# A graph kernel's first edge walk: two spans share one scatter, odd spans fetch four rows late, positions are picked by halves of 256 nodes

## The chip, the cores and the metric

The kernel runs on one core of a Trainium2 chip. The core has five engines that run side by side and meet only at semaphores: TensorE (PE), VectorE (DVE), ScalarE (ACT), GpSimd (POOL) and SyncE (SP). Sixteen DMA engines move data between main memory (HBM) and the on-chip buffer. The metric is the device time of one launch in microseconds (us); lower is better.

## The reference, cut to what matters

Two graph layers run over 12,500 nodes with 128 features and 200,000 edges; the edges come sorted by `dst`. Only the first layer needs distances and four weighted sums:

```python
h = relu(x @ W_ft + b_ft); pos = h[:, :3]
dpos = pos[src] - pos[dst]                     # per edge
dist = norm(dpos); dist_norm = dist / max(dist)
dir_sum = sum(dpos / (dist + 1e-8))
transformed = h[src] @ W_conv + b_conv
for i in range(4):                             # four views
    v_rel = velocity_factor * minimum(dist_norm, v_obs[i])
    aberr = sqrt(1 - v_rel**2) / (1 + v_rel * dir_sum)
    agg   = segment_sum(transformed * aberr, dst)
    ...                                        # batch norm, relu, attention
# dense layers, layer norm; then layer 2:
deg = segment_sum(edge_weight, src); out = segment_sum(w * h1[dst], src)
```

`max(dist)` is needed before any weight is known, so the edges are walked twice in layer 1. Layer 2 sums by `src`, by which the edges are not sorted, so the first walk also sorts them.

## The kernel before, in words

**Spans.** The 200,000 edges are cut into 157 spans of ten columns of 128 edges (a column is a tile with one edge per partition). The loops of all engines run over spans, two to a loop pass (`chunks`, L768); each engine has its own body and its own order, and all waits are semaphore counts.

**First walk, per span.** POOL fetches the rows of the `src` nodes of the first seven columns from the node table, one indirect DMA per column (L838, `w_src_row`); these are the *early* columns. Of the other three, the *late* ones, only the three position numbers are needed now. SP stores the early rows in span order for the second walk (L799) and loads a window of 56 `dst` positions (L792). To pick positions without a fetch, PE spreads an index over all partitions by a product with the identity (L949 for `dst`, L959 for `src`, both into the PSUM tile `w_pr`), ACT makes a one-hot matrix of it in two steps, |x - p| (L891, `w_apart`) and relu(1 - |x - p|) (L895, `w_pick`, `w_pick_lo`), and PE multiplies that with the positions (L996 into `w_pd`, L1008 into `w_pg`). For late columns the one-hot runs over the node within a tile of 128 nodes, so `w_pg` holds 98 tiles x 3 numbers, of which DVE keeps one tile by a comparison (L1102, `w_masked`) and a sum (L1116, `w_late_pos`). DVE then subtracts and measures (L1120 to L1128).

**The sort, per span.** DVE marks for each edge which of 49 buckets of 256 `src` nodes it is in (L1085, `w_hot`), PE counts for each edge the earlier ones of its bucket (L968, L972, into `w_pf`), DVE keeps the count of the own bucket (L1135, L1138, `w_slot_no`) and spreads the edge's record to that slot (L1141, L1147, `w_vals`), and PE collects records by bucket (L985, `w_rec`, one row per bucket). ACT takes them out (L910, L913), DVE finds where each bucket goes on (L1161 to L1167, `place`), and POOL writes all buckets with one indirect DMA, the *scatter* (L850, 64 rows of 56 slots). The first 109 spans are *dense*: a bucket's edges follow each other closely. The last 48 are *static*: three spans share a fixed stretch of 128 slots in each bucket.

**What sets the order.** POOL's body is `gather(q); scatter(q-2)`. A gather waits for its indices (`stage_index` on ACT), for the store of the span two before, and for `measured` of the span two before. `stage_index` waits until the rows of two spans before have landed, and everything that ACT does for a span stands behind it.

**Second walk.** With the weights known, SP loads the stored rows back (L1449), POOL fetches the rows of the three late columns (L1563), DVE and ACT make weighted one-hot matrices (L1483, L1490, L1517), and PE sums each half span (L1550). Row buffers are four spans deep. Later stages (normalisation, dense layers, layer 2) are not touched by the change.

Of the kernel before, what the change touches and what calls it, by code (L numbers as in the profile page):

```python
# [4 lines left out]
P = 128  # L5
# [9 lines left out]
LATE = 3  # L15
EARLY = 2 * TPU - LATE
# [64 lines left out]

def gate(eng, sem, value, passed):

    if isinstance(value, int) and value <= 0:
        return
    eng.wait_ge(sem, value)
    eng.sem_inc(passed, 1)
# [15 lines left out]
def resnorm_gnn(nc, x, src, dst, edge_weight, W_ft, b_ft, W_conv, b_conv, velocity_factor,  # L103
# [25 lines left out]
    REGION = BLOCKED * P + DENSE + CELL + 8  # L129
# [3 lines left out]
    assert ZERO_PART * ZERO_PARTS * P == REGIONS * REGION * 2 and CELL <= WIN and NT < P  # L133

# [17 lines left out]
    with top:  # L152
# [400 lines left out]
        with ExitStack() as ctx:  # L553
# [39 lines left out]
            def _(dve):  # L593
# [28 lines left out]
                for half, bits in ((src_lo, P - 1), (src_hi, 2 ** 15 - P)):  # L622
# [58 lines left out]
        with nc.If(is_sorted()):  # L681

            with ExitStack() as ctx:
                SPT = 2 * TPU
                zeros = tensor(ctx, "w_zeros", [P, ZERO_PART])
                at_src = [tensor(ctx, f"w_at_src{h}", [P, EARLY], I32) for h in range(2)]
                src_row = [tensor(ctx, f"w_src_row{h}", [P, EARLY, ROW]) for h in range(2)]
                slots = tensor(ctx, "w_slots", [P, SPT], BF16)
# [3 lines left out]
                grid_rest = tensor(ctx, "w_grid_rest", [P, NT, 3])  # L692
                grid_parts = tensor(ctx, "w_grid_parts", [P, 3, NT, 3], BF16)
                apart = tensor(ctx, "w_apart", [P, TPU * P], BF16)
                pick = [tensor(ctx, f"w_pick{a}", [WIN, TPU * P], BF16) for a in range(2)]
                pick_lo = tensor(ctx, "w_pick_lo", [P, LATE * P], BF16)
                late_lo = tensor(ctx, "w_late_lo", [P, LATE], BF16)
                late_hi = [tensor(ctx, f"w_late_hi{h}", [P, LATE]) for h in range(2)]
                tile_start_i = tensor(ctx, "w_tile_start_i", [P, NT, 3], I32)
                tile_start = tensor(ctx, "w_tile_start", [P, NT, 3])  # L700
# [4 lines left out]
                starts_i = tensor(ctx, "w_starts_i", [REGIONS, BLOCKED], I32)  # L705
                start = tensor(ctx, "w_start", [REGIONS, NG])
                limit = tensor(ctx, "w_limit", [REGIONS, NG])
                reached = tensor(ctx, "w_reached", [REGIONS, NG + 1])
                place_at = tensor(ctx, "w_place_at", [REGIONS, 1])
                over_limit = tensor(ctx, "w_over_limit", [REGIONS, 1])  # L710
# [3 lines left out]
                neg_p = tensor(ctx, "w_neg_p", [P, 1])  # L714
                one_c = tensor(ctx, "w_one_c", [P, 1])
                masked = tensor(ctx, "w_masked", [P, LATE, NT, 3])
# [6 lines left out]
                hot_f = [tensor(ctx, f"w_hot_f{h}", [P, SPT, NB]) for h in range(2)]  # L723
                ranked = tensor(ctx, "w_ranked", [P, SPT, NB], BF16)
                slot_no = tensor(ctx, "w_slot_no", [P, SPT])
                slot_max = tensor(ctx, "w_slot_max", [P, SPT])
                slot_hot = tensor(ctx, "w_slot_hot", [P, SPT, CELL])
                vals = [tensor(ctx, f"w_vals{h}", [P, 2, SPT, CELL]) for h in range(2)]
                rec_sb = [tensor(ctx, f"w_rec_sb{h}", [REGIONS, CELL, 2]) for h in range(2)]
                rec_sign = tensor(ctx, "w_rec_sign", [NB, CELL])  # L730
                in_cell = [tensor(ctx, f"w_in_cell{h}", [REGIONS, 1]) for h in range(2)]
                at_cell = [tensor(ctx, f"w_at_cell{h}", [REGIONS, 1], I32) for h in range(2)]
                pr = bank(ctx, "w_pr", [P, 1024])
                pg = [bank(ctx, f"w_pg{a}", [P, NT, 3]) for a in range(LATE)]
# [20 lines left out]

                def outside(q):
                    return isinstance(q.c, int) and not 0 <= q.c < NG

                def turn(q):

                    return q.c // 2 if isinstance(q.c, int) else (q.c - q.h) // 2

                def chunks(eng, body):

                    for c in range(4):
                        body(Quad(c, c % 2))
                    end = (NG - 1) // 2 * 2
                    with eng.Fori(2, end // 2) as m:  # L768
                        for h in range(2):
                            body(Quad(2 * m + h, h))  # L770
# [2287 lines left out]
```

## Time and profile before

| | us |
|---|---|
| median of three runs (4360.19 to 4367.25) | 4362.94 |
| the profiled execution, its own time | 4370.33 |
| its span, first to last instruction | 4368.7 |

| stretch (us from the start of the span) | PE busy | DVE busy | ACT busy | POOL busy | PE clock granted |
|---|---|---|---|---|---|
| first walk, 400 to 1600 | 71% | 83% | 55% | 77% | 0.83 |
| second walk, 1900 to 2590 | 89% | 86% | 70% | 69% | 1.00 |

### The profile page before, as it was taken

To read this page: it belongs to the slowest core of one execution; us is meant where nothing else is said; L and a number is where in the kernel's file an instruction comes from. 1 tells how busy PE (TensorE), PEld (TensorE's weight loads), DVE (VectorE), ACT (ScalarE), POOL (GpSimd) and SP (SyncE) were. 2 spreads that over 40 slices of the span, in tenths; PEclk is the share of its full clock that TensorE was granted. 3 is DMA by queue.
4 is the path that set the end of the run, shared out by engine and by line. 5 is a ranking of instruction groups with operands and counts; after the bars stand their busy time and mean duration, and the time that the engine had idled before them with its cause. 6 is when DMAs were issued, how large, how long until landed. Compare 5 with 4: busy or idle time off the path is not lost. (4 is left out here: it accounts for less than half of the span.)

```text
span 4368.7 us, 109313 instructions
## 1 busy us (share of the span) xinstructions
PE 3386.5 (78%) x28263; PEld 2966.8 (68%) x28263; DVE 3365.1 (77%) x9801; ACT 2602.2 (60%) x6433; POOL 2912.2 (67%) x2977
## 2 busy tenths in 40 slices
PE   6467767777776777258888871888699999999998
PEld 4355555555555555258888861777599999999998
DVE  2788888888888888888888876666577777777776
ACT  3355555555555555346777750443577887888786
POOL 3577777777777777346666650177577777777775
PEclk9688888888888888679999995999799999999999
DMA  5334344344444444257888777477333333333332
GB/s 152 91 107 110 106 109 110 107 111 108 111 108 109 108 112 107 52 131 197 203 205 201 204 196 244 146 228 217 93 75 72 75 75 72 76 75 72 75 75 55
DMA packets 593526, 533.13 MB, mean 122 GB/s; under 512 B 330741, under 2 KB 488001, under 8 KB 593447
## 3 DMA queue, kind: packets, MB, share of 16 engines
q1 hardware_dynamic: 454310, 302.03, 24.8%
q0 software_dynamic: 95728, 195.53, 20.0%
q10 hardware_dynamic: 43409, 34.66, 2.5%
q8 instruction: 32, 0.52, 0.1%
q14 instruction: 47, 0.39, 0.0%
HBM read 348.87 MB, written 183.04 MB: 122 GB/s over the span
## 5 line engine op out<-in xcount | busy, mean ns | idle before, releaser
L838 POOL DMA_INDIRECT w_src_row<-node_table,w_at_src x1099 | 1101.3, 1002 | 339.6 <-issue 275.7
L2417 POOL DMA_INDIRECT edge_room<-h_table,g_at_dst x980 | 937.4, 957 | 312.7 <-issue 268.9
L1550 PE MATMUL w_pw<-w_weighed,w_row_in 128*128 128x224 f32 x3140 | 627.8, 357 | 181.5 <-ACT w_weighed L1517 114.4
L1550 PEld LDWEIGHTS w_pw<-w_weighed,w_row_in 128*128 128x128 f32 x3140 | 584.4, 191 | 224.8 <-issue 179.2
L1563 POOL DMA_INDIRECT w_row_in<-node_table,w_at_late x471 | 483.7, 1027 | 263.7 <-issue 183.1
L949 PE MATMUL w_pr<-ident_b,w_slots 128*56 128x128 bf16 x1570 | 167.2, 246 | 504.1 <-ACT w_apart L891 464.5
L949 PEld LDWEIGHTS w_pr<-ident_b,w_slots 128*56 128x56 bf16 x1570 | 108.7, 118 | 569.4 <-ACT w_apart L891 484.3
L2548 PE MATMUL g_ps<-edge_room,g_same 128*128 128x129 f32 x3920 | 481.5, 278 | 0.0
L1517 ACT ACTIVATE w_weighed<-w_put,aberr_room 128x56 f32<-128x56 f32 x1570 | 398.3, 329 | 112.7 <-DVE w_put L1483 105.6
L2548 PEld LDWEIGHTS g_ps<-edge_room,g_same 128*128 128x128 f32 x3920 | 454.3, 192 | 0.0
L2648 DVE TENSOR_TENSOR g_pick<-g_sp,g_node_f 128x1024 bf16<-128x1024 f32 x196 | 239.5, 1222 | 261.3 <-PE g_sp L2512 243.1
L2636 DVE TENSOR_SCALAR g_same<-g_iota_f,g_lo,g_record 128x256 f32<-128x256 f32 x1176 | 410.0, 416 | 7.9 <-DVE g_lo L2626 7.7
L985 PE MATMUL w_rec<-w_vals,w_hot_f 128*49 128x112 f32 x3140 | 403.5, 294 | 1.4 <-issue 1.4
L2560 PE MATMUL g_ps<-edge_room,g_win_same 128*128 128x129 f32 x3136 | 394.6, 279 | 10.8 <-ACT edge_room L2469 10.8
L1490 DVE TENSOR_TENSOR w_weighed<-w_put,aberr_room 128x280 f32<-128x280 f32 x942 | 368.0, 446 | 41.3
L985 PEld LDWEIGHTS w_rec<-w_vals,w_hot_f 128*49 128x49 f32 x3140 | 367.8, 146 | 26.9 <-issue 17.1
L1981 POOL DMA_INDIRECT early_room<-h_low,pre_at x196 | 187.4, 956 | 284.9 <-DMA h_low<-h 225.5
L2560 PEld LDWEIGHTS g_ps<-edge_room,g_win_same 128*128 128x128 f32 x3136 | 367.3, 192 | 10.9 <-issue 10.9
L891 ACT ACTIVATE w_apart<-w_pr,w_neg_p 56x640 bf16<-56x640 f32 (+1 forms) x471 | 338.6, 719 | 52.7 <-PE w_pr L959 19.6
L868 ACT COPY w_at_src<-src_i 128x7 int32 (+1 forms) x157 | 30.9, 197 | 555.6 <-DMA w_src_row<-node_table,w_at_src 522.1
L2434 ACT ACTIVATE src_lo<-g_iota_f,g_neg_lo 128x256 bf16<-128x256 f32 x784 | 334.0, 500 | 12.5 <-DVE g_in_win L2609 12.5
L2443 ACT ACTIVATE g_win_same<-src_hi,g_win_record 128x256 f32<-128x256 bf16 x784 | 334.1, 496 | 9.9
(316 smaller groups left out, 6843.9 us busy)
## 6 DMA issues: line engine op xcount, KB each, us to landing
gathered<-w_src_row SPq DMA_DIRECT2D x157, 462.0 KB
w_row_in<-gathered SPq DMA_DIRECT2D x157, 462.0 KB
aggT<-w_total SPq DMA_DIRECT2D x157, 224.0 KB
aggT<-w_zeros ACTq DMA_DIRECT2D x157, 159.5 KB
a_in<-aggT SPq DMA_DIRECT2D x50, 500.0 KB
a_again<-aggT SPq DMA_DIRECT2D x24, 1024.0 KB, 6.4
w_src_row<-node_table,w_at_src POOLq DMA_INDIRECT x1099
edge_room<-h_table,g_at_dst POOLq DMA_INDIRECT x980, 2.5
```

What stands on the lines that cost most here:

```text
L838: pool.indirect_dma_start(src_row[q.h][:, k, :], None, node_table, bass.IndirectOffsetOnAxis(ap=at_src[q.h][:, k:k + 1], axis=0),).then_in ...
L891: nc.scalar.activation(apart[0:rows_, 0:width], pr[0:rows_, 0:width], ACT.Abs, bias=neg_p[0:rows_, 0:1]).then_inc(seen, 1)
L985: last = nc.tensor.matmul(rec[0:NB, :, :], hot_f[q.h][:, t, :], vals[q.h][:, :, t, :], start=(t == 0), stop=(t == SPT - 1))
L1490: last = nc.vector.tensor_tensor(weighed[b % 4][:, :, v, :], put[b % 4][:, :, :], aberr[:, v, here].unsqueeze(2).to_broadcast([P, TPU, WIN ...
L1517: last = nc.scalar.activation(weighed[b % 4][:, k, v, :], put[b % 4][:, k, :], ACT.Copy, scale=aberr[:, v, bass.ds(u * TPU + k, 1)])
L1550: last = nc.tensor.matmul(pw[b % 4][:, :, :], row_in[s][:, b % 2 * TPU + k, 0:F], weighed[b % 4][:, k, :, :], start=(k == 0), stop=(k == T ...
L1563: pool.indirect_dma_start(row_in[s][:, EARLY + a, :], None, node_table, bass.IndirectOffsetOnAxis(ap=at_late[s][:, a:a + 1], axis=0),).the ...
L2417: pool.indirect_dma_start(h_row[r][:, j, 0:F], None, h1_table, bass.IndirectOffsetOnAxis(ap=at_dst[r][:, j:j + 1], axis=0),).then_inc(rows ...
L2443: last = nc.scalar.activation(win_same[e][:, j, :], equal[:, j, :], ACT.Copy, scale=win_record[q.h][:, r * PW + j, 1:2])
L2548: last = nc.tensor.matmul(ps[q.h][t][:, :], same[r][:, j, t * P:(t + 1) * P], rows_of(q, r, j), start=(r == 0 and j == 0), stop=False, ski ...
L2560: last = nc.tensor.matmul(ps[q.h][t][:, :], win_same[e][:, j, t * P:(t + 1) * P], win_row[e][:, j, :], start=False, stop=(r == PARTS - 1 a ...
L2636: last = nc.vector.tensor_scalar(same[r][:, j, :], iota_f[:, :], lo[r][:, j:j + 1], record[r][:, j, 1:2], ALU.is_equal, ALU.mult)
```

## The change

- **Shared scatters.** The first 96 spans of the first walk alternate: a dense one, then a static one. Their one-hot bucket matrices go to the two halves of a 128-column matrix (`w_hot_wide`), both spans add into one `w_rec`, and one scatter of 128 rows writes both. The other 61 dense spans are as before, one scatter each. The class `Span` carries the numbers.
- **Four late columns** in chunks with an odd number, three in the others: early rows are seven and six in turn, in both walks.
- **Late positions by halves.** `w_pg` is picked against tiles of 256 nodes, each in two halves of 128, so ACT makes two distances per late column and PE six products of 147 columns instead of three of 294; DVE masks 147 numbers per column instead of 294.
- **Spreads in three banks.** `w_pr` becomes three tiles: columns 0 to 3, 4 to 7, then the late ones, then 8 and 9 in the first tile again. PE spreads for the next span before it goes on, and picks for the whole span after.
- **Own slot by a maximum.** The counting matrix has 4096 on its diagonal, so the largest count is that of the own bucket: one reduction from PSUM (L1242 in the changed file) in place of a product, a sum and a running maximum.
- **Order.** POOL issues three gathers, then the scatter of three spans before, then the other gathers. DVE marks the buckets of the next span after ranking, and places two spans later.

```diff
-LATE = 3
-EARLY = 2 * TPU - LATE
+LATES = (3, 4)
+LATE = max(LATES)
+EARLY = 2 * TPU - min(LATES)
+OWN = 4096.0
...
+                def in_pairs(i, j):
+                    d, other = j // 2, FIRST_BLOCKED if j % 2 else 0
+                    first = early_of(other)
+                    rows = TWO * i + TWO * ((d + 1) // 2) + ((d + 1) % 2) * first
+                    return (4 * i + j, 2 * i + (d + other), SPT - early_of(d + other), 2 * i + d, rows,
+                            2 * i + d, True)
...
                     def body(q):
-                        gather(q)
-                        scatter(q.back(2))
+                        gather(q, range(0, 3))
+                        scatter(q.back(3))
+                        gather(q, range(3, q.early))
...
+                    def find_late(q, at):
+                        m = q.late * P
+                        act.wait_ge(spread, at + 1)
+                        after(act, pick_ready, at)
+                        for i in range(2):
+                            last = nc.scalar.activation(apart[:, i * m:(i + 1) * m], pr[2][:, 0:m], ACT.Abs,
+                                                        bias=neg_p[i][:, 0:1])
...
                     def body(q):
                         stage_index(q.back(-1))
                         if not outside(q):
-                            find(q, 0, pick[0], WIN, TPU * P, picked, q.c)
-                            find(q, 1, pick[1], WIN, TPU * P, picked, q.c)
+                            find_slots(q, 4 * q.n, 0, 4, pr[0])
+                            find_slots(q, 4 * q.n + 1, 4, 4, pr[1])
                         stage_slots(q.back(-1))
+                        if not outside(q):
+                            find_late(q, 4 * q.n + 2)
+                            find_slots(q, 4 * q.n + 3, 8, 2, pr[0])
                         cast_hot(q)
...
+                            to, which = (rec[:, :, :], hot_wide) if q.paired else (rec[0:NB, :, :], hot_thin)
+                            last = nc.tensor.matmul(to, which[q.h][:, t, :], vals[q.h][:, :, t, :],
+                                                    start=(opens and t == 0),
+                                                    stop=(closes(q) and t == SPT - 1),
...
-                        nc.vector.tensor_tensor(ranked[:, :, :], pf[:, :, :], hot[q.h][:, :, :],
-                                                ALU.mult).then_inc(ranked_ready, 1)
...
-                        chain.link(nc.vector.tensor_reduce(slot_no[:, :], ranked[:, :, :], axis=AX.X,
-                                                           op=ALU.add))
-                        nc.vector.tensor_tensor(slot_max[:, :], slot_max[:, :], slot_no[:, :], ALU.max)
+                        nc.vector.tensor_reduce(slot_no[:, tiles(q)], pf[:, :, :], axis=AX.X,
+                                                op=ALU.max).then_inc(ranked_ready, 1)
...
                     def gather(g, i, s):
                         gate(pool, late_staged[s], i + 1, pool_passed)
                         gate(pool, unit_summed, 2 * (g - ALL + 1), pool_passed)
-                        for a in range(LATE):
+                        for a in range(LATES[s % 2]):
```

On POOL, inside the loop of the first walk before (a `w_src_row` row is a gather, a `sorted_table` row the scatter, `x7` that it is issued seven times):

```order
L86 REGISTER_ALU
L838 DMA w_src_row<-node_table,w_at_src 128x132 x7
L86 ISA
L850 DMA sorted_table<-w_rec_sb,w_at_cell 331776x2
L86 REGISTER_ALU
```

and the first three spans of a loop pass now, of four that a pass has in the paired part:

```order
L896 DMA w_src_row<-node_table,w_at_src 128x132 x3
L100 REGISTER_ALU
L100 ISA
L909 DMA sorted_table<-w_rec_sb,w_at_cell 334848x2
L896 DMA w_src_row<-node_table,w_at_src 128x132 x4
L100 REGISTER_ALU
L896 DMA w_src_row<-node_table,w_at_src 128x132 x6
L100 REGISTER_ALU
L100 ISA
L896 DMA w_src_row<-node_table,w_at_src 128x132 x3
```

One scatter stands for two spans, inside the gathers of the first, and a span has seven gathers or six.

On PE, one span before, with its neighbours (`w_pr` rows are spreads, `w_rec` records, `w_pd` and `w_pg` positions):

```order
L972 MATMUL w_pf<-w_hot,w_ones_b 128x49
L959 MATMUL w_pr<-ident_b,w_late_lo 128x128 x3
L985 MATMUL w_rec<-w_vals,w_hot_f 49x112 x10
L996 MATMUL w_pd<-w_win_parts,w_pick 128x9 x10
L1008 MATMUL w_pg<-w_grid_parts,w_pick_lo 128x294 x9
L949 MATMUL w_pr<-ident_b,w_slots 56x128 x10
L968 MATMUL w_pf<-w_hot,w_before_b 128x490
```

and now:

```order
L1054 MATMUL w_pf<-w_hot,w_ones_b 128x49
L1070 MATMUL w_rec<-w_vals,w_hot_wide 128x112 x10
L1030 MATMUL w_pr<-ident_b,w_slots 56x128 x2
L1083 MATMUL w_pd<-w_win_parts,w_pick 128x9 x10
L1030 MATMUL w_pr<-ident_b,w_slots 56x128 x8
L1096 MATMUL w_pg<-w_grid_parts,w_pick_lo 128x147 x18
L1041 MATMUL w_pr<-ident_b,w_late_lo 128x128 x4
L1050 MATMUL w_pf<-w_hot,w_before_b 128x490
```

The spreads of the next span moved ahead of the late picks and of the count; two of this span's ten stand behind the record.

On DVE, from the end of the measuring to the next span before:

```order
L1128 TENSOR_REDUCE edge_room<-w_dpos 128x10
L1135 TENSOR_TENSOR w_ranked<-w_pf,w_hot 128x490
L1138 TENSOR_REDUCE w_slot_no<-w_ranked 128x10
L1140 TENSOR_TENSOR w_slot_max<-w_slot_max,w_slot_no 128x10
L1141 TENSOR_TENSOR w_slot_hot<-count_f,w_slot_no 128x560
L1147 TENSOR_TENSOR w_vals<-w_slot_hot,w_pair 128x560 x2
L1161 TENSOR_TENSOR w_place_at<-w_reached,w_start 64x1
L1164 TENSOR_SCALAR w_at_cell<-w_place_at 64x1
L1167 TENSOR_TENSOR w_reached<-w_place_at,w_in_cell 64x1
L1085 TENSOR_TENSOR w_hot<-w_hi_iota,w_bucket 128x490
```

and now:

```order
L1235 TENSOR_REDUCE edge_room<-w_dpos 128x10
L1242 TENSOR_REDUCE w_slot_no<-w_pf 128x10
L1245 TENSOR_TENSOR w_slot_hot<-w_cell_iota,w_slot_no 128x560
L1251 TENSOR_TENSOR w_vals<-w_slot_hot,w_pair 128x560 x2
L1192 TENSOR_TENSOR w_hot<-w_hi_iota,w_bucket 128x490
L1266 TENSOR_TENSOR w_place_at<-w_reached,w_start 128x1
L1269 TENSOR_SCALAR w_at_cell<-w_place_at 128x1
L1272 TENSOR_TENSOR w_reached<-w_place_at,w_in_cell 128x1
```

Two instructions are gone, the mark stands ahead of the placing, and the last three rows are issued in every second span only while spans are paired.

## Rows read from the trace of the kernel before

**Rows 1.** Page, part 1: the span.

```profile
span 4368.7 us, 109313 instructions
```

**Rows 2.** Windows: stretch, length, busy us (instructions) by engine, granted clock, DMA share, GB/s.

```profile
400.00:1600.00 1200.00, 853.78 (x7094) 632.86 (x7095) 1000.06 (x2755) 660.30 (x1607) 920.41 (x918) 0.83 0.41 109
1900.00:2590.00 690.00, 613.95 (x3083) 571.85 (x3083) 594.69 (x1539) 483.65 (x1845) 476.69 (x464) 1.00 0.80 201
```

**Rows 3.** Timeline of POOL, first walk: start, us, engine, line, names, [idle before].

```profile
168.92 0.94 POOL L838 DMA_INDIRECT w_src_row<-node_table,w_at_src  x1 [3.79 <-DVE edge_room L1128]
...
1790.79 0.95 POOL L838 DMA_INDIRECT w_src_row<-node_table,w_at_src  x1 [0.30 <-issue]
```

**Rows 4.** Groups by form, POOL, 400 to 1600: count, busy, mean ns, idle before.

```profile
L838 POOL DMA_INDIRECT w_src_row<-node_table,w_at_src x803 | 800.3, 997 | 244.8 <-issue 198.8 <-DMA sorted_table<-w_rec_sb,w_at_cell 27.1 <-DVE edge_room L1128 15.6
L850 POOL DMA_INDIRECT sorted_table<-w_rec_sb,w_at_cell x115 | 120.6, 1048 | 35.0 <-issue 28.6 <-DVE w_at_cell L1164 6.4
```

**Rows 5.** Timeline of DVE around 815 us.

```profile
808.85 0.73 DVE L1085 TENSOR_TENSOR w_hot<-w_hi_iota,w_bucket 128x490 bf16<-128x490 bf16 x1
...
815.38 0.67 DVE L1135 TENSOR_TENSOR w_ranked<-w_pf,w_hot 128x490 bf16<-128x490 f32 x1 [1.09 <-PE w_pf L972]
...
820.06 0.67 DVE L1085 TENSOR_TENSOR w_hot<-w_hi_iota,w_bucket 128x490 bf16<-128x490 bf16 x1 [0.58 <-issue]
```

**Rows 6.** Groups by form, DVE, 400 to 1600.

```profile
L1102 DVE SCALAR_TENSOR_TENSOR w_masked<-w_tile_start,w_late_hi,w_pg 128x294 f32<-128x294 f32 x345 | 159.1, 517 | 0.0
L1116 DVE TENSOR_REDUCE w_late_pos<-w_masked 128x9 f32<-128x882 f32 x115 | 151.8, 1320 | 0.0
...
L1135 DVE TENSOR_TENSOR w_ranked<-w_pf,w_hot 128x490 bf16<-128x490 f32 x115 | 76.6, 666 | 67.7 <-PE w_pf L972 66.0 <-issue 1.4
L1138 DVE TENSOR_REDUCE w_slot_no<-w_ranked 128x10 f32<-128x490 bf16 x115 | 76.4, 664 | 3.9
```

**Rows 7.** Timeline of ACT, one span from its index copy on.

```profile
811.52 0.20 ACT L868 COPY w_at_src<-src_i 128x7 int32 x1 [3.43 <-DMA w_src_row<-node_table,w_at_src]
811.67 0.79 ACT L891 ACTIVATE w_apart<-w_pr,w_neg_p 56x640 bf16<-56x640 f32 x1
812.49 0.83 ACT L895 ACTIVATE w_pick<-w_apart,w_one_c 56x640 bf16<-56x640 bf16 x1
813.42 0.79 ACT L891 ACTIVATE w_apart<-w_pr,w_neg_p 56x640 bf16<-56x640 f32 x1
...
815.70 0.58 ACT L891 ACTIVATE w_apart<-w_pr,w_neg_p 128x384 bf16<-128x384 f32 x1
```

**Rows 8.** Timeline of PE late in the first walk, merged: a slow span, a fast one.

```profile
1773.18 0.73 PE L949 MATMUL w_pr<-ident_b,w_slots 128*56 128x128 bf16 x5 [3.62 <-ACT w_apart L891]
...
1776.53 3.22 PE L985 MATMUL w_rec<-w_vals,w_hot_f 128*49 128x112 f32 x20
...
1782.69 0.44 PE L949 MATMUL w_pr<-ident_b,w_slots 128*56 128x128 bf16 x5 [0.97 <-ACT w_apart L891]
...
1784.69 2.12 PE L985 MATMUL w_rec<-w_vals,w_hot_f 128*49 128x112 f32 x20
...
1787.08 1.31 PE L1008 MATMUL w_pg<-w_grid_parts,w_pick_lo 128*128 128x294 bf16 x9
```

**Rows 9.** Windows of those two spans, columns as in group 2.

```profile
1773.20:1779.60 6.40, 6.40 (x38) 4.97 (x38) 4.63 (x12) 4.37 (x9) 4.77 (x5) 0.56 0.42 121
1782.70:1788.40 5.70, 5.68 (x57) 4.30 (x57) 5.46 (x15) 4.36 (x9) 4.33 (x5) 1.00 0.56 151
```

**Rows 10.** Page, part 5: products whose weights have 128 columns in f32.

```profile
L2548 PE MATMUL g_ps<-edge_room,g_same 128*128 128x129 f32 x3920 | 481.5, 278 | 0.0
```

**Rows 11.** Groups by form, POOL, second walk (1891 to 2590).

```profile
L1563 POOL DMA_INDIRECT w_row_in<-node_table,w_at_late x471 | 483.7, 1027 | 263.7 <-issue 183.1 <-ACT w_at_late L1507 42.9 <-PE w_pw L1550 37.7
```

**Rows 12.** Timeline of POOL, the first gather of the second walk.

```profile
1891.09 1.19 POOL L1563 DMA_INDIRECT w_row_in<-node_table,w_at_late  x1 [48.42 <-issue]
```

**Rows 13.** Timeline of PE, the last sum of the second walk.

```profile
2597.15 4.02 PE L1550 MATMUL w_pw<-w_weighed,w_row_in 128*128 128x224 f32 x20 [0.96 <-DVE w_total L1475]
```

More of the change, by code:

```diff
@@ L79, in back, with __init__ @@
         return Quad(self.c - lag, (self.h - lag) % 2)
+class Span:
+    def __init__(self, make, j):
+        self.make, self.j, self.h = make, j, j % 2
+        self.n, self.chunk, self.late, self.turn, self.rows, self.nth, self.paired = make(j)
+        self.early = 2 * TPU - self.late
+    def back(self, lag):
+        return Span(self.make, self.j - lag)
 def gate(eng, sem, value, passed):
@@ L754, in resnorm_gnn, with early_of @@
                 block = ctx.enter_context(nc.Block())
-                def outside(q):
[L757 to L766, printed above, removed]
-                    end = (NG - 1) // 2 * 2
-                    with eng.Fori(2, end // 2) as m:
-                        for h in range(2):
-                            body(Quad(2 * m + h, h))
-                    for c in range(end, NG + 2):
-                        body(Quad(c, c % 2))
+                def early_of(chunk):
+                    return SPT - LATES[chunk % 2]
@@ L866, in stage_index @@
                             return
-                        after(act, rows_in[q.h], 16 * EARLY * turn(q))
-                        nc.scalar.copy(at_src[q.h][:, :], src_i[:, early_tiles(q)])\
+                        if not (isinstance(q.n, int) and q.n < 2):
+                            act.wait_ge(rows_in[q.h], 16 * q.back(2).rows)
+                        nc.scalar.copy(at_src[q.h][:, 0:q.early], src_i[:, early_tiles(q)])\
                             .then_inc(index_ready, 1)
@@ new lines, in pick_late @@
+                        after(pe, masked_ready, q.n)
+                        for a in range(q.late):
+                            for i in range(2):
+                                for j in range(3):
+                                    at = i * q.late * P + a * P
+                                    last = nc.tensor.matmul(
+                                        pg[a // 2][:, a % 2, :, :].rearrange("p c t -> p (c t)"),
+                                        pick_lo[:, at:at + P],
+                                        grid_parts[:, j, i, :, :].rearrange("p c t -> p (c t)"),
+                                        start=(i == 0 and j == 0), stop=(i == 1 and j == 2))
+                            if a % 2 == 1 or a == q.late - 1:
+                                last.then_inc(grid_picked, 1)
@@ L1051, in _ @@
+                    chain.link(last)
                     chain.link(nc.vector.tensor_copy(tile_start[:, :, :], tile_start_i[:, :, :]))
```

445 lines of the change are left out of this document (256 added, 189 removed).

## The prediction

> **What bounds the kernel now.** I read the page's span [rows 1], then the windows of both walks [rows 2], then what stood before each engine's work, stage by stage. By busy time DVE leads in the first walk: 1000 of 1200 us against POOL's 920 [rows 2]. That is misleading. POOL's groups there are 803 gathers, busy 800.3 and idle 244.8, and 115 scatters, busy 120.6 and idle 35.0 [rows 4]. The four numbers add up to 1200.7: POOL has no other time. The idle is 0.30 us ahead of every instruction, even where the row names a releaser (244.8 / 803 = 0.305), so POOL never waits. A gather costs 1045.1 / 803 = 1.301 us, a scatter 155.6 / 115 = 1.353. Seven and one make 10.46 us per span. From the third span's first gather, at 168.92, to the end of the last, at 1791.74, 155 spans take 1622.8 us, 10.47 each [rows 3]. So POOL sets the pace.
>
> DVE stands close behind. It starts marks at 808.85 and 820.06, 11.21 us apart, of which 1.09 are a wait for PE and 0.58 the loop's branch, paid every second span [rows 5]; 11.21 - 1.09 - 0.58 leaves 9.54, and with half a branch 9.8 us per span. A change that shortened POOL alone would gain 0.6 us per span and then stand on DVE. PE and ACT wait: ACT 3.43 us ahead of its index copy for landed rows, PE 3.62 us behind ACT [rows 7, 8].
>
> In the second walk POOL does 471 gathers: busy 483.7, idle 263.7, of which 48.4 lie before the walk [rows 11, 12]. That is 699 us in 157 spans; 141 of the idle are the 0.30 us, so 625 us are work (1.327 each) and 74 are waiting, 0.47 us per span. The walk lasts from 1891.09 to 2601.17, 710 us [rows 12, 13]. POOL has a tenth of slack there.
>
> **The change, part by part.**
>
> *POOL, first walk.* Even chunks (79) keep seven gathers, odd ones (78) have six: 78 gathers fewer. 96 spans share 48 scatters: 48 fewer. At the mean prices the saving is 78 x 1.301 + 48 x 1.353 = 166 us. A removed instruction might have been an unhindered one: 0.95 + 0.30 = 1.25 [rows 3]; then it is 126 x 1.25 = 157. I take 161. Per span POOL then needs 6.5 x 1.301 + 0.5 x 1.353 = 9.13 us in pairs and 9.81 in the 61 single spans. The scatter has 128 rows instead of 64. The trace has none like it, but a gather of 128 rows is no dearer than a scatter of 64 (997 against 1048 ns [rows 4]); bounds are 0 and +0.3 us, a quarter on a scatter, for 48 of them, 15 us; I take 0.
>
> A mean gather is 0.05 us above the 0.95 of the undisturbed one [rows 3, 4]. The Trainium skill, SBUF — State Buffer, "The single rule", says that DVE and GpSimd share one port pair, and that a VectorE instruction with two SBUF inputs holds up a GpSimd one that reads SBUF until it ends. By that rule the hold-ups belong to DVE's slot and value products, which every span keeps, so they don't shrink with the gathers; the sum would then be the 157 and not the 166.
>
> *DVE must stay below 9.13.* Gone: the product (0.67) [rows 6] and a small maximum, with gaps 0.8. The reduction now reads PSUM in f32; a sum over 490 costs 0.66 [rows 6], and I keep that. The masks go from three of 294 to 3.5 of 147. One costs 0.517; halving its width saves between nothing and half, so 3.5 x 0.26 to 3.5 x 0.517 against 1.55 now, -0.6 to +0.3; I take -0.3, nearer to the saving, since the two sums show that DVE's time goes mostly by the count of numbers (1.32 for 882, 0.66 for 490) [rows 6]. The sum of 882 numbers at 1.32 [rows 6] becomes one of 515, contiguous: in proportion 0.77, -0.55. Placing halves in pairs, -0.25. Together 9.8 - 0.8 - 0.3 - 0.55 - 0.25 = 7.9 us, and 8.1 in singles (8.7 with the worst mask). DVE stops being the second bound.
>
> *ACT grows.* The step from one 640-column pair to the next is 813.42 - 811.67 = 1.75 us; Abs over 640 is 0.79 and over 384 0.58, so 0.82 ns a column [rows 7]. Pairs of 512 cost 1.75 - 2 x 128 x 0.82 ns = 1.54, the pair of 256 1.12. A late step has two Abs and a Relu twice as wide: for three columns 2 x 0.58 + (0.83 + 128 x 0.82 ns) + 0.1 = 2.2, for four 2.6. With the index copy 0.15, the cast 0.6 and the copies, outputs and DMA issue at 0.8, a span is 0.15 + 2 x 1.54 + 1.12 + 2.4 + 0.6 + 0.8 = 8.15 us. It was covered by the 3.43 us of waiting [rows 7]; 1.0 of it stays in pairs.
>
> *PE.* A fast span takes, from its second spread to the end of its late picks, 1788.39 - 1782.69 = 5.7 us, and with the first spread (0.44) 6.1 [rows 8]. Late picks grow from 9 x 294 = 2646 columns to 21 x 147 = 3087: 1.31 x 1.17 = 1.53. Weights of the record are 128 columns wide instead of 49; a product with such weights over 129 columns takes 481.5 / 3920 = 0.123 us [rows 10], 20 take 2.46 against 2.12 at most. So 6.7 us. The new order makes one ring: positions, spreads, late picks, late spread, count, record, the last two spreads (6.7 together), then ACT's last pair (1.1), then positions again: 7.8 us plus waits passed on, below 9.13.
>
> *What is late next.* With 7.9, 8.15 and 7.8 below 9.13, POOL keeps the pace. Its own waits: a gather needs `measured` of two spans before. Counted from the landing that lets ACT start on that span, ACT takes 6.7 us to its last pick (8.15 without cast, copies and outputs), PE 0.4 + 0.8 + 1.5 to the last late pick, DVE some 3 to mask, sum and measure: 12.5. The gather in question starts nearly two spans, some 16 us, behind that landing, so the wait is covered with 4 us to spare. The scatter stands three spans back now, behind three gathers, and is covered by more. What a stalled scatter would hold is the rest of that span's gathers, and behind them ACT's next index copy.
>
> *Ends.* The position table is split in two halves (eight small instructions for four) and a few constants are added while DVE idles; +2 us, bounds 0 and +5.
>
> *Second walk.* 78 gathers more: 549 x 1.327 = 728.5 us of POOL work in a walk of 710. POOL becomes its bound. Ends: if the 1.25 of the unhindered gather held, 549 x 1.25 = 686 would fit, +0; if all 0.47 us of waiting stayed, (728.5 + 74) - 699 = +103. The waits named are for ACT's index copy and PE's sum [rows 11], which a slower POOL meets earlier, so most go; behind the last gather stand a landing and the rest of a sum, some 5 us: 728.5 + 5 - 710 = +24. With a quarter of the waits left I take +32.
>
> Sum: -161 + 2 + 32 = -127 us. The profiled execution took 4370.33, so 4243; the median lies 7.4 lower at 4362.94, and the prediction for the median is **4236**.
>
> **The rivals.**
> *A, a chain instead of POOL.* ACT at 8.15 and the ring at 7.8 leave a microsecond. If PE is slow for part of each span, or waits on DVE add up, pairs run at 9.8 like the singles: (10.47 - 9.8) x 155 = -104, net -70: 4293. For it: four engines within 15%; slow PE spans exist now. Against: a longer span has less idle before it.
> *B, PE at its low clock, slower.* A span after 3.62 us of idle ran at a granted 0.56, near the 1.2 GHz level; one after 0.97 us at 1.00 [rows 8, 9]. From the second spread to the end of the record they take 1779.75 - 1773.18 = 6.57 and 1786.81 - 1782.69 = 4.12: a factor of 1.6. If the new order lets PE fall low and stay there, the ring is 6.7 x 1.6 + 1.1 = 11.8 us: (11.8 - 10.47) x 155 = +206, +34 of the rest: 4603. It decides, as a loss, from a ring of 10.25 us on. Against: a ring that long leaves PE next to no idle time, and idle time is what stood ahead of the slow span. The Trainium skill, TensorE: Matmul & The Clock Gate, "What's actually happening", says that activity releases the throttle; by that a full ring would cure itself, and the trace, fast where little idle lay ahead, agrees.
> *C, the second walk stands on its four-gather spans.* If fours and threes don't even out over the four buffers, each span costs 4 x 1.327 = 5.31 against 4.52: +124, net -35: 4328. Against: POOL may run spans ahead.
> *D, more gain.* Fewer hold-ups and no loss in the second walk: -166 alone, 4197.
> That the saving is not there at all would need POOL to have waited before; its rows leave no room.
>
> **How the numbers follow.** Forecast 0.62 (its own range 4205 to 4268), A 0.20, C 0.06, D 0.08, B 0.04. The range, 4195 to 4300, takes in D, A and the bounds of the second walk up to +95, and leaves out C and B and some of A. 0.2% is 9 us, what the three runs' spread lets one tell. Only B is slower: 0.04; within 0.2%: 0.02 (the far end of A); faster: 0.94.
>
> **What would show it.** POOL's groups in the first walk: 1021 gathers and 109 scatters, still with 0.30 us ahead of each and no named wait; spans at 9.1 in pairs, 9.8 after; ACT waiting for rows about 1 us. In the second walk POOL without waits, spans at 4.65. Wrong: POOL waiting on `measured` or `cell_ready` (A), a granted clock below 0.7 with spans beyond 10 (B), second-walk spans above 5 (C).

## The result, and the profile after

The changed kernel takes 4227.43 us (4226.45 to 4232.98) against 4365.09 for the kernel before in the same comparison: ratio 0.9688, 95% interval 0.9672 to 0.9705. On a second chip the gain was smaller, since the kernel before ran faster there: 4221.53 against 4332.85, ratio 0.9747 (0.9733 to 0.9760). There is no trace of the kernel before from that chip, so where its 32 us lie is open; everything below that compares before and after in stages is from the first pair of traces.

The span and the engines' sums, from the page of after:

```profile
span 4231.4 us, 113593 instructions
...
PE 3339.0 (79%) x30222; PEld 3086.3 (73%) x30222; DVE 3104.4 (73%) x9431; ACT 2820.5 (67%) x6760; POOL 2866.4 (68%) x2930
```

The span fell by 137.3 us from [rows 1]. Windows of the three stretches that answer to [rows 2] (first walk in pairs, in singles, second walk; columns as there):

```profile
200.00:1000.00 800.00, 622.22 (x6464) 545.59 (x6465) 602.37 (x1820) 612.07 (x1344) 613.79 (x607) 0.89 0.42 116
1100.00:1620.00 520.00, 376.73 (x3946) 328.41 (x3946) 377.44 (x1196) 383.40 (x900) 398.96 (x398) 0.85 0.40 109
1745.00:2460.00 715.00, 618.41 (x3099) 582.31 (x3098) 598.62 (x1549) 487.18 (x1856) 550.16 (x541) 0.99 0.79 195
```

DVE no longer leads: 75% of the paired stretch, from 83% before. PE's granted clock rose from 0.83 to 0.89.

POOL's groups by form in the paired stretch (200 to 1000), where a scatter has 128 rows, then in the singles (1100 to 1620), where it has 64; they answer to [rows 4]:

```profile
L896 POOL DMA_INDIRECT w_src_row<-node_table,w_at_src x564 | 572.1, 1014 | 172.1 <-issue 154.4 <-DVE w_at_cell L1269 9.2 <-DMA gathered<-w_src_row 3.0
L909 POOL DMA_INDIRECT sorted_table<-w_rec_sb,w_at_cell x43 | 42.6, 990 | 14.4 <-issue 14.4
...
L896 POOL DMA_INDIRECT w_src_row<-node_table,w_at_src x345 | 352.1, 1020 | 105.2 <-issue 90.0 <-DVE w_at_cell L1269 9.5 <-DMA gathered<-w_src_row 2.7
L909 POOL DMA_INDIRECT sorted_table<-w_rec_sb,w_at_cell x53 | 48.9, 923 | 16.2 <-issue 16.2
```

Idle is still 0.305 us ahead of each gather, so POOL waits for nothing and sets the pace: (572.1 + 172.1 + 42.6 + 14.4) / 87 spans = 9.21 us in pairs, 522.4 / 53 = 9.86 in singles. A mean gather became dearer, 1014 to 1020 ns against 997, and a scatter became cheaper: the one of 128 rows takes 990 ns, 0.07 us more than the one of 64 in the singles (923), but less than the 1048 that 64 rows took before.

Four places on POOL's and PE's timelines of after give the stages: the first gather of the third span, the last gather of the walk, the first of the second walk, the last sum:

```profile
165.59 1.51 POOL L896 DMA_INDIRECT w_src_row<-node_table,w_at_src  x1 [6.68 <-DVE edge_room L1235]
...
1631.37 0.94 POOL L896 DMA_INDIRECT w_src_row<-node_table,w_at_src  x1 [0.30 <-DVE w_at_cell L1269]
...
1734.49 1.19 POOL L1676 DMA_INDIRECT w_row_in<-node_table,w_at_late  x1 [48.13 <-ACT w_at_late L1619]
...
2464.82 1.40 PE L1663 MATMUL w_pw<-w_weighed,w_row_in 128*128 128x224 f32 x6 [0.78 <-DMA w_row_in<-node_table,w_at_late]
```

Against [rows 3, 12, 13], in us:

| stretch | before | after | difference |
|---|---|---|---|
| start to third span's first gather | 168.9 | 165.6 | -3.3 |
| 155 spans of the first walk | 1622.8 | 1466.7 | -156.1 |
| last gather to the second walk | 99.4 | 102.2 | +2.8 |
| second walk, first gather to last sum | 710.1 | 731.7 | +21.6 |
| the rest | 1767.5 | 1765.2 | -2.3 |

The first row isn't the change's: the first gather came 4.2 us earlier in after, and another copy of the old walk (the fourth experiment) had it at 140.33 instead of 143.78 too. The 155 spans are the whole gain, and the second walk gave 14% of it back. One trace fixes such a stretch to some 8 us only: the fourth experiment's kernel, as fast as the one before, took 1615.1 for the 155 spans, and a second trace of after took 1460.1.

The second walk's POOL group (1736 to 2460, so without the wait ahead of the walk), answering to [rows 11], and the wait of PE that came in its place (waits view: total, times, longest):

```profile
L1676 POOL DMA_INDIRECT w_row_in<-node_table,w_at_late x548 | 557.0, 1017 | 167.0 <-issue 149.3 <-PE w_pw L1663 10.7 <-ACT w_at_late L1619 7.0
```

```profile
PE w_pw L1663 <- DMA w_row_in<-node_table,w_at_late: 86.4, 72, 2.6
```

POOL lost its 74 us of waiting, and PE, which before named no wait for late rows from 1900 to 2590, now waits for them: the two have changed places.

The engines that had to stay below POOL, by their groups from 200 to 1000: first DVE (the masks and what they wait for, the slot's reduction, the sums of four and of three late units), then ACT, then PE.

```profile
L1210 DVE SCALAR_TENSOR_TENSOR w_masked<-w_tile_start,w_late_hi,w_pg 128x147 f32<-128x147 f32 x305 | 98.0, 365 | 127.9 <-PE w_pg L1096 123.6
...
L1242 DVE TENSOR_REDUCE w_slot_no<-w_pf 128x490 f32 x86 | 57.5, 668 | 3.3 <-PE w_pf L1054 1.1
L1224 DVE TENSOR_REDUCE w_late_pos<-w_masked 128x12 f32<-128x588 f32 x44 | 33.2, 755 | 0.0
L1224 DVE TENSOR_REDUCE w_late_pos<-w_masked 128x9 f32<-128x441 f32 x43 | 25.9, 603 | 0.0
```

```profile
L930 ACT COPY w_at_src<-src_i 128x6 int32 x42 | 8.3, 197 | 94.4 <-DMA w_src_row<-node_table,w_at_src 94.4
```

```profile
L1070 PE MATMUL w_rec<-w_vals,w_hot_wide 128*128 128x112 f32 x1722 | 212.5, 278 | 0.0
L1083 PE MATMUL w_pd<-w_win_parts,w_pick 56*128 56x9 bf16 x870 | 35.5, 165 | 179.6 <-ACT w_pick L956 179.6
```

DVE waits 1.5 us a span for the late picks, PE 2.1 for ACT's picks, and ACT 94.4 us in 87 spans for landed rows (10.7 more ahead of the copies of seven): all three have room.

### The profile page after: what moved, and what is told of

Its sections match the earlier page's. It is cut to its first block and busy times, and to the rows that moved or that the text cites. A ratio compares the mean times of both kernels' runs of the same rounds, so it can differ in the third digit from the quotient of the medians.

```text
span 4231.4 us, 113593 instructions
## 1 busy us (share of the span) xinstructions
PE 3339.0 (79%) x30222; PEld 3086.3 (73%) x30222; DVE 3104.4 (73%) x9431; ACT 2820.5 (67%) x6760; POOL 2866.4 (68%) x2930
## 5 line engine op out<-in xcount | busy, mean ns | idle before, releaser
L896 POOL DMA_INDIRECT w_src_row<-node_table,w_at_src x1021 | 1039.5, 1018 | 318.6 <-issue 274.5
L1676 POOL DMA_INDIRECT w_row_in<-node_table,w_at_late x549 | 558.2, 1017 | 215.2 <-issue 149.3
L952 ACT ACTIVATE w_apart<-w_pr,w_neg_p 56x512 bf16<-56x512 f32 (+1 forms) x471 | 287.9, 611 | 103.1 <-PE w_pr L1030 77.9
L1210 DVE SCALAR_TENSOR_TENSOR w_masked<-w_tile_start,w_late_hi,w_pg 128x147 f32<-128x147 f32 x549 | 175.5, 365 | 245.5 <-PE w_pg L1096 240.0
L1083 PE MATMUL w_pd<-w_win_parts,w_pick 56*128 56x9 bf16 x1570 | 64.3, 165 | 360.6 <-ACT w_pick L956 355.5
L1083 PEld LDWEIGHTS w_pd<-w_win_parts,w_pick 56*128 56x128 bf16 x1570 | 50.4, 96 | 386.1 <-ACT w_pick L956 386.1
L2639 PE MATMUL g_pw<-g_held_part,g_pick 128*128 128x128 bf16 x4704 | 296.6, 220 | 38.4 <-DVE g_pick L2761 28.6
L1096 PE MATMUL w_pg<-w_grid_parts,w_pick_lo 128*128 128x147 bf16 x3294 | 326.6, 273 | 0.0
```

What stands on the lines that cost most here:

```text
L896: pool.indirect_dma_start(src_row[q.h][:, k, :], None, node_table, bass.IndirectOffsetOnAxis(ap=at_src[q.h][:, k:k + 1], axis=0),).then_in ...
L1676: pool.indirect_dma_start(row_in[s][:, 2 * TPU - LATES[s % 2] + a, :], None, node_table, bass.IndirectOffsetOnAxis(ap=at_late[s][:, a:a + ...
L2639: last = nc.tensor.matmul(pw[e][:, j, :], pick[e][:, j, i, :], held_part[k][:, r * PW + j, i, :], start=(i == 0 and k == 0), stop=(i == BL ...
```

## The experiments

Each ran beside the kernel before on its chip. The edits are shown in short, some of them as pseudo-code. Stage figures are read from each trace as in the table above; sums of POOL's work are over its timeline in the 155 spans.

**1. Three late units in every span.**

```diff
-LATES = (3, 4)
+LATES = (3, 3)
```

> The changed kernel with three late columns in every chunk, so seven gathers per span in the first walk and three in the second. If POOL's instructions set the pace of both walks: 78 gathers more in the first walk at 1.32 us, +103 us there; the second walk goes back from 4.65 to about 4.5 us per span, -22; together about 4308 us against 4227. If instead the lighter DVE pass and PE's new order brought the gain, and the gathers had room: nothing in the first walk, -22 in the second, about 4205.

Measured: 4296.99 us, ratio 0.9852 (0.9835 to 0.9868). The 155 spans took 1553.5 us, 86.8 more than after; the second walk 708.0, 23.7 less. So POOL's count decides in the first walk, but each of the 77 gathers more in these spans is worth 1.13 us and not the 1.32 expected: a mean gather took 1002 ns in them, in after 1016. The second walk falls by little, since other work ends last in it.

**2. Four late units in every span.**

```diff
-LATES = (3, 4)
+LATES = (4, 4)
```

> The changed kernel with four late columns in every chunk: six gathers per span in the first walk, four in the second. If POOL still sets the pace: 79 gathers fewer in the first walk, 8.6 us per span in pairs and 9.2 in singles, -104; the second walk has 628 gathers x 1.317 = 827 us of POOL work, +100; together within 15 us of 4227. If a chain through ACT (8.35 us by my sum) and PE is as long as POOL's pass already: first walk gains at most 30, second walk +100, about 4297.

Measured: 4230.87 us, ratio 0.9692 (0.9676 to 0.9708), the same as after. The 155 spans took 1362.2 us, 104.5 less, and the second walk 835.8, 104.1 more. A gather is worth 1.34 us in the first walk (78 fewer in these spans) and 1.32 in the second (79 more): with 3.5 a span the second walk already stands on POOL, and with 3 (experiment 1) it did not.

**3. The shared scatter undone alone.**

```diff
-    rec_sb[e][cells(q), :, :]  # one scatter of 128 rows
+    for z in range(2 if q.paired else 1):  # two of 64, the second by at_high
+        rec_sb[e][half, :, :]
```

> The changed kernel with the shared scatter undone alone: in the paired spans the 128 rows are written by two scatters of 64 rows, one after the other (DVE computes the second half's places with one more small instruction every second span). If POOL sets the pace: 48 scatters more at 1.23 to 1.33 us, +59 to +64 us, about 4289. If the sharing brought nothing: 4227.

Measured: 4282.63 us, ratio 0.9820 (0.9803 to 0.9836): 55 us more. The 155 spans took 1508.7, 42 more, and that is the whole distance of the two profiled executions (spans 4272.4 and 4231.4); the profiled one was the fastest of its runs, that of after the slowest. The 48 scatters more cost POOL 43.5 us of work and 14.4 of gaps, 57.9 where 59 to 64 were expected, but its gathers came 15.9 us cheaper (1000 ns each, not 1016). Experiments 1 and 3 together account for 125 of the 138 us by the medians, and for 99 of the 137 between the traces (1's span is 4289.0).

**4. In the kernel before, the own slot by a maximum.**

```diff
-    ranked = pf * hot; slot_no = sum(ranked); slot_max = max(slot_max, slot_no)
+    slot_no[:, tiles(q)] = max(pf)   # 4096 on the diagonal of before_b
```

> The kernel before with one part of the change alone: the own slot by a maximum over counts with 4096 on the diagonal, which takes 0.8 us per span off DVE and nothing off POOL. If POOL set the pace before: the same within 10 us of 4365, DVE waiting more. If DVE (9.8 us per span by my sum, against POOL's 10.47) was the real bound or shared it: up to 0.8 x 157 = 125 us less, about 4240 to 4320.

Measured: 4363.32 us, ratio 1.0008 (0.9998 to 1.0018). 0.8 us of DVE's work a span gone moved nothing. DVE just waits longer, by its groups from 400 to 1600: ahead of the same reduction (67.7 of idle before, [rows 6]), and above all ahead of the placing. Two groups of this run, then the placing in the kernel before:

```profile
L1142 DVE TENSOR_REDUCE w_slot_no<-w_pf 128x490 f32 x116 | 77.5, 668 | 92.4 <-PE w_pf L978 90.3 <-issue 1.9
L1165 DVE TENSOR_TENSOR w_place_at<-w_reached,w_start 64x1 f32 x115 | 17.4, 151 | 66.8 <-ACT w_rec_sign L919 66.3
...
L1161 DVE TENSOR_TENSOR w_place_at<-w_reached,w_start 64x1 f32 x114 | 16.7, 147 | 14.5 <-ACT w_rec_sign L913 14.5
```

**5. In the kernel after, that edit undone alone.**

```diff
-    slot_no[:, tiles(q)] = max(pf)
+    ranked = pf * hot; slot_no = sum(ranked); slot_max = max(slot_max, slot_no)
```

> The kernel after, with the own slot found as before the change (a product with the marks over 490 elements, then a sum, and a running maximum) and no weight of 4096 on the diagonal: this one edit undone alone. It gives VectorE about 0.5 us a span, from SBUF and PSUM inputs. Theory, that POOL bounds the first walk and VectorE has 1.2 us a span to spare: the time stays within 15 us of 4227. Rival, that VectorE's work was what the change had to make room for: 157 spans by 0.3 to 0.6 us more, 4275 to 4320.

Measured: 4230.35 us, ratio 0.9760 (0.9745 to 0.9775); the kernel after had 4227.43 and 4221.53 on its two chips (0.9747 on the second), and the intervals overlap, so no loss is shown. The 155 spans took 1465.5, as in after. DVE's wait for the late picks, 127.9 us from 200 to 1000 in after, shrank to 67.5 and paid for it. DVE has room.

**6. What makes a gather dear: the slot product left out.** A gather on POOL's timeline of after is 0.94 or 0.95 us, or it is longer. The longer ones start while DVE is at a product of two SBUF tables: of the 563 gathers that start from 200 to 1000, 135 do so during a slot or a value product and take 1.22 us on average, the other 428 take 0.948. POOL, then DVE, from 599 to 620 us (`x2` are two products in a row):

```profile
599.72 1.37 POOL L896 DMA_INDIRECT w_src_row<-node_table,w_at_src  x1 [0.31 <-issue]
601.40 0.95 POOL L896 DMA_INDIRECT w_src_row<-node_table,w_at_src  x1 [0.30 <-issue]
...
606.41 1.07 POOL L896 DMA_INDIRECT w_src_row<-node_table,w_at_src  x1 [0.31 <-issue]
607.79 1.22 POOL L896 DMA_INDIRECT w_src_row<-node_table,w_at_src  x1 [0.30 <-issue]
...
619.39 1.49 POOL L896 DMA_INDIRECT w_src_row<-node_table,w_at_src  x1 [0.30 <-issue]
```

```profile
599.53 1.39 DVE L1251 TENSOR_TENSOR w_vals<-w_slot_hot,w_pair 128x560 f32<-128x560 f32 x2
...
605.93 0.74 DVE L1245 TENSOR_TENSOR w_slot_hot<-w_cell_iota,w_slot_no 128x560 f32<-128x560 f32 x1
606.79 1.39 DVE L1251 TENSOR_TENSOR w_vals<-w_slot_hot,w_pair 128x560 f32<-128x560 f32 x2
...
619.31 1.39 DVE L1251 TENSOR_TENSOR w_vals<-w_slot_hot,w_pair 128x560 f32<-128x560 f32 x2
```

```diff
-    slot_hot = (cell_iota == slot_no)
+    # slot_hot stays zero
```

> The kernel after, without VectorE's product that marks each edge's own slot (560 elements a span, in-place of it a table of zeros, so that the sorted records are all zeros). Theory, that VectorE's products of two SBUF tables hold up POOL while it writes a gather's descriptors: the mean gather of the first walk falls from 1.018 us to 0.95 to 0.98, a pair of spans by 0.5 to 0.9 us of POOL, the 155 spans by 45 to 70 us, the time to 4160 to 4185. Rival, that a gather of the first walk takes about 1 us whatever VectorE does, or is slowed by something else: the mean gather stays within 0.01 us of 1.018 and the time within 12 us of 4227.

Measured: the 155 spans took 1444.7 us, 22 less than the first trace of after and 15 less than its second (1460.1, experiment 8), with a mean gather of 995 ns. The direction is the theory's, the size a third of it, and the mean gather stayed above the 0.98 that it allowed. (The whole took 4927.54 us, ratio 1.1358 with 1.1339 to 1.1377: with the records all zeros, what lies behind the second walk took 2508.6 us and not 1765. Only the first walk is read from it.)

**7. The own slots in PSUM**, so that this product has one SBUF input and is done all the same; and with four late units in every span.

```diff
-    pf = bank(ctx, "w_pf", [P, SPT, NB]);  slot_no in SBUF
+    pf_bank = bank(ctx, "w_pf", [P, SPT * NB + SPT]);  slot_no = pf_bank[:, SPT * NB:]
```

> The kernel after, with each span's ten own slots kept beside the prefix counts in PSUM, so that the product that marks the slots has one input in SBUF and not two; its running maximum is taken by one more VectorE instruction of ten elements a partition. All else is as after. Theory of the two SBUF inputs: the hold-up by this one product goes, the 155 spans lose 30 to 65 us, the time comes to 4165 to 4200. Rival (a hold-up that goes by VectorE's output into SBUF or does not exist): within 12 us of 4227.

> As slot_psum, with four late units in every span (the table of late units is 4, 4). With four and four the kernel after gave 4231, the first walk 104 us less and the second 104 us more. If the first walk is bound by POOL's gathers alone, slot_psum takes here 27 to 58 us of its 1362 too (twelve gathers a pair, not thirteen), and the time comes to 4170 to 4205. If another engine then bounds it (VectorE works some 7.9 us of a span of 8.8), the first walk loses under 20 us, and the time comes to 4210 to 4232.

Measured: 4212.98 us, ratio 0.9717 (0.9704 to 0.9731), and 4216.41 with fours, ratio 0.9725 (0.9712 to 0.9739). The first time lies between the ranges of theory and rival, in neither; experiment 8 repeats it beside the kernel after. The 155 spans took 1444.3 us: to have one input in PSUM is worth just what leaving the product out was worth (1444.7). With fours they took 1352.7, only 9.5 below experiment 2. The second reading on record for that holds: at 8.7 us a span other engines stand just behind POOL. Its gathers came 16.6 us cheaper in these spans, but its gaps grew by 6.8; the idle put down to `measured` (L1237, L1235 in experiment 2) rose from 12.9 to 16.9 us in the stretch 200 to 1000.

**8. After again, the own slots in PSUM again, and on top of that both value products**, on one chip, since chips differ.

```diff
+    pair_now (PSUM) = copy of pair[:, 0, tiles(q)]
-    vals[:, w] = slot_hot * pair[:, w, tiles(q)]
+    vals[:, 0] = slot_hot * pair_now;  slot_no = copy of pair[:, 1, tiles(q)];  vals[:, 1] = slot_hot * slot_no
```

> The kernel after, unchanged, on the same chip as the two that follow, because the kernel before was 30 us apart between the chips of the earlier comparisons (4365 and 4335). Expected 4220 to 4235 whatever the theory; what counts is its distance to the other two.

> The own slots in PSUM, as slot_psum, now beside the kernel after on one chip. In the traces its 155 spans were 22 us shorter than the kernel's after (1444.3 against 1466.7), its gathers 27 ns shorter. Theory (the product of two SBUF tables holds up POOL's descriptors): 15 to 25 us below after_again. Rival (the 22 us were the chip): within 5 us of it.

> As slot_psum, and the two products of slots and edge vectors (560 elements each, the largest pieces of VectorE's span at 0.74 us) also get their second input from PSUM, by two copies of ten elements a span. Theory of the two SBUF inputs: the 560-element mark gave 22 us for one product; these two give 20 to 45 us more, so 35 to 70 us below after_again, unless VectorE (about 8.5 us a span with the copies, against POOL's 9.3) comes to bound it, which keeps the gain above zero but under 20. Rival (only a product that writes right behind a read of PSUM holds POOL up, or nothing is left to win): within 8 us of slot_psum_again.

Measured: 4221.53, 4209.63 and 4185.34 us; ratios 0.9747 (0.9733 to 0.9760), 0.9712 (0.9699 to 0.9726) and 0.9659 (0.9646 to 0.9672). The 155 spans took 1460.1, 1444.6 and 1418.3 us. So 12 us for the first product, 3 short of what was expected, and 24 for the other two. POOL's gathers from 200 to 1000, one line for each of the three kernels in that order:

```profile
L896 POOL DMA_INDIRECT w_src_row<-node_table,w_at_src x565 | 572.0, 1012 | 173.4 <-issue 154.9 <-DVE w_at_cell L1269 9.4 <-DVE edge_room L1235 4.8
```

```profile
L898 POOL DMA_INDIRECT w_src_row<-node_table,w_at_src x573 | 566.8, 989 | 175.2 <-issue 157.9 <-DVE w_at_cell L1272 7.3 <-DVE edge_room L1237 5.4
```

```profile
L899 POOL DMA_INDIRECT w_src_row<-node_table,w_at_src x582 | 560.8, 964 | 179.8 <-issue 164.0 <-DVE w_at_cell L1275 5.5 <-DVE edge_room L1238 5.4
```

On the timelines of the last, gathers that lie on the changed products keep their 0.94, and the one that starts on the mark of the next span, still a product of two SBUF tables, is held (POOL, then DVE):

```profile
605.90 0.94 POOL L899 DMA_INDIRECT w_src_row<-node_table,w_at_src  x1 [0.30 <-issue]
607.15 1.43 POOL L899 DMA_INDIRECT w_src_row<-node_table,w_at_src  x1 [0.30 <-issue]
608.88 0.94 POOL L899 DMA_INDIRECT w_src_row<-node_table,w_at_src  x1 [0.30 <-issue]
```

```profile
605.79 0.74 DVE L1255 TENSOR_TENSOR w_vals<-w_slot_hot,w_pf 128x560 f32<-128x560 f32 x1
606.45 0.73 DVE L1258 TENSOR_TENSOR w_vals<-w_slot_hot,w_pf 128x560 f32<-128x560 f32 x1
607.09 0.67 DVE L1195 TENSOR_TENSOR w_hot<-w_hi_iota,w_bucket 128x490 bf16<-128x490 bf16 x1
```

That mark shows how the hold works. From 200 to 1000, gathers that start 0.05 us into it take 1.43 us, at 0.30 us 1.18, at 0.44 us 1.05, and from 0.58 us on 0.94; those that start before it, be it by 0.02 us, take 0.94 as well. The held ones all end some 0.81 us after the mark's end. So a gather is held for what is left of a product that has already begun, and a product that begins later doesn't hold it.

**9. The same in the second walk: the best version.**

```diff
+    near (PSUM) = copies of slot and aberr for the span
-    put = (count_f == slot[:, here]);  weighed = put * aberr[:, v, here]
+    put = (count_f == near[:, 0, at]);  weighed = put * near[:, v + 1, at]
```

> As vals_psum, and in the second walk VectorE's four products of a unit (280 elements each, the mark of the slots and three weighed views) take their small input from PSUM, by two copies a span. Theory of the two SBUF inputs: the second walk's gathers fall from 1.018 us to about 0.96 us, POOL's 3.5 a span from 4.65 to some 4.4 us, and the walk ends at the floor that TensorE showed with three late units a span (708 us): 15 to 24 us off the 731 of vals_psum, the time at 0.960 to 0.963 of the kernel before. Rival (VectorE, at 85% of that walk and given two copies and a wait a span, comes to bound it): the walk takes 725 to 745 us and the time stays at 0.965 to 0.970.

Measured: 4145.04 us, ratio 0.9560 (0.9547 to 0.9573), beyond the theory's 0.960. The second walk took 692.4 us, 39.0 less than the 731.4 of vals_psum; its gathers from 1750 to 2380 there and here, one line for each (of 499 that start in it here, one is longer than 0.96 us):

```profile
L1682 POOL DMA_INDIRECT w_row_in<-node_table,w_at_late x477 | 485.2, 1017 | 145.4 <-issue 128.0 <-PE w_pw L1669 10.1 <-ACT w_at_late L1625 7.3
```

```profile
L1691 POOL DMA_INDIRECT w_row_in<-node_table,w_at_late x500 | 471.9, 944 | 152.4 <-issue 131.9 <-PE w_pw L1678 11.6 <-ACT w_at_late L1634 8.8
```

The 708 us of experiment 1 weren't TensorE's floor: with three late units PE waits there for the early rows (46.2 of 61.6 us from 1850 to 2400), of which every second span has one more to load.

## Why the prediction was right, and where its sizes were off

**The mechanism held.** The forecast was 4236 us, measured were 4227.43. POOL set the pace before and after; of the range's other cases none came. A needed pairs at 9.8: they ran at 9.21. B needed a low clock: 0.89. C needed 5.31 us a span in the second walk: it took 4.66. D needed fewer hold-ups and no loss in the second walk: a gather was held longer, and the walk lost 21.6. In the span the sum was -127 and became -137.3.

**First walk, -161 predicted, -156.1 measured.** The term was a middle between 157, the price of unhindered gathers, and 166, the mean price. DVE's products stayed while the gathers went, the mean gather rose from 997 to 1014 ns, and pairs took 9.21, not 9.13. The Trainium skill, SBUF — State Buffer, "Who interferes with whom" (the single rule), says that a VectorE instruction with two SBUF inputs contends with a GpSimd instruction that reads SBUF. The trace agrees with the page, and experiments 6 to 9 show the cause: with one input of these products in PSUM the mean falls to 964 ns in the first walk and 944 in the second.

That the measured number lies next to the 157 is in part luck. Over the 155 spans the gathers together came to 59 us above 0.945 us each before and to 71 in after, so the hold-ups did not stay but grew by some 13 us. The mean scatter fell from 1043 to 958 ns, a gain of 9 us that the prediction did not have. The two all but cancel, and in a second trace of after (experiment 8) the hold-ups were 63 us.

**DVE at 7.9 us.** 9.21 less the 1.5 of waiting for late picks leaves 7.7. Masks: 3.5 x 0.365 = 1.28 against 1.55, -0.27 where -0.3 was taken; the late sum (0.755 + 0.603) / 2 = 0.68 for 0.77; the slot's reduction 0.668 for 0.66. That DVE would now wait for PE's late picks was not foreseen; it costs nothing, as experiment 5 shows by filling half of that wait.

**ACT and PE.** ACT keeps (94.4 + 10.7) / 87 = 1.2 us of its wait, where 1.0 was predicted. The record with 128 columns of weights takes 20 x 212.5 / 1722 = 2.47 us, the bound that was taken. The ring of 7.8 stayed below POOL: PE still waits 2.1 us a span for ACT's picks.

**Second walk, +32 predicted, +21.6 measured: the mis-sized term.** The floor of +24 was the right figure: 549 gathers at the old price and 5 us behind them, 733.5, against 731.7. The quarter of POOL's waits that was added on top did not stay, since POOL is never early any more. Experiments 1 and 2 bracket it: 4.51 us a span with three gathers, where POOL waits, and 5.32 with four, all of it POOL's.

**Ends, +2 predicted.** The start of the first walk took 0.9 us more (25.1 to 26.0 from the first gather to the third span's, with a wait of 6.68 against 3.79). Left out of the sum was the closing maximum, which now runs over all 1570 slot numbers; but it is not what made the +2.8 between the walks. DVE waits behind it, as before (6.71 us there), for the next stage to begin. Its group from 1630 to 1740, then DVE's timeline:

```profile
L1288 DVE TENSOR_REDUCE crowd<-w_slot_no 128x1 f32<-128x1570 f32 x1 | 1.8, 1789 | 0.0
...
1647.38 0.06 DVE L286 MEMSET edge_room<- 64x5 f32 x1 [8.44 <-PEq L181]
```

Experiment 5, without that maximum over 1570, took 103.4 us between the walks where after took 102.2, and experiment 4, with it, 99.2 where the kernel before took 99.4. The stretch goes with the late columns, 99.0 us with threes (experiment 1) and 105.8 with fours (experiment 2); what ends last in it is open.

**What each part was worth.** The odd spans' fourth late unit 58 to 70 us net (experiment 1), the shared scatter 41 to 55 (experiment 3), by traces and by medians. The own slot by a maximum was worth nothing before (experiment 4) and nothing clear of the chips' difference now (experiment 5). The halves of 256 nodes, the third bank and the new order were not undone alone, so the rest, 13 to 38 us, is not shared out among them, chance and what experiments 1 and 3 share. Nor is it shown that POOL's saving needed them: that DVE would have stood in the way at 9.8 us a span is the prediction's sum, and no run tried it.

## What to carry to other kernels

Where one engine has no idle but a constant gap ahead of every instruction, count its instructions: here the count times the undisturbed price forecast the whole cut, though parts undone alone came to between 0.9 and 1.3 us an instruction in the traces. Freeing another engine moved nothing (experiment 4), unless its instructions lengthened those of the first (experiments 6 to 9). When work is moved to a stage with slack, price it there at the rate at which the slack ends, and expect the next piece to be neutral. Before taking more work off a GpSimd that only issues indirect DMAs, look at what lengthens each one: here VectorE's small broadcast inputs, copied to PSUM, gave 36 us of the kernel's time by the first walk and 39 us in the second walk's trace without removing any work.

## What was not expected of the hardware

Leaving a VectorE product out and giving it one PSUM input were worth the same to POOL's gathers (1444.7 and 1444.3 us for 155 spans), although the slot product takes nearly as long as before (0.743 us by its group in after, 0.730 with one input in PSUM). An undisturbed gather of 128 rows takes 0.94 to 0.95 us and a held one up to 1.51; the product of two bf16 tables over 490 elements holds a gather as well (1.43). The hold is one-sided: the 68 slot products from 200 to 1000 of after that begin while POOL is at a gather or a scatter take 0.743 us, the 18 others 0.742. The kernel before differed by 32 us between two chips (4365.09 and 4332.85) while the kernel after differed by 6; why is open.
